# The order of channel mix, transform, turns and weight signs in the layers of a spectral network

### What is the reference?

```python
def spectral_conv(x, w1, w2):
    x_ft = jnp.fft.rfft2(x)
    out_ft = jnp.zeros(...)
    out_ft = out_ft.at[:, :, :M1, :M2].set(jnp.einsum('bixy,ioxy->boxy', x_ft[:, :, :M1, :M2], w1))
    out_ft = out_ft.at[:, :, -M1:, :M2].set(jnp.einsum('bixy,ioxy->boxy', x_ft[:, :, -M1:, :M2], w2))
    return jnp.fft.irfft2(out_ft, s=(h, w))
...
for i in range(LAYERS):
    x1 = spectral_conv(h, w1, w2)                     # 12 x 12 modes, 32 x 32 channels each
    x2 = jnp.einsum('bchw,oc->bohw', h, conv_w[i])    # the channel mix
    h = x1 + x2 + conv_b[i]
    h = layer_norm(h, ln_g[i], ln_b[i])               # over the channels
    if i < LAYERS - 1: h = gelu(h)
```

### What was edited?

PE, in the layers: the channel mix of the second unit, `conv(k, 1, True)`, goes ahead of the transform along w, `fwd_w`. ACT: the two sign activations into wslot, one for each of two weight slots, are no longer issued together after slot k = 1; the second goes after slot k = 2. They no longer raise a semaphore of their own, and POOL's wait counts only the sign activations of `w_raw`. DVE, in the layers: the turns of w and z go between the two scalings instead of behind both, and the sum of the second unit goes ahead of the turn of the modes.

```diff
@@ pool, add_weights
-                then(pool, "w_scaled", 3 * done + 2 + second)
+                then(pool, "w_scaled", 2 * done + 1 + second)
@@ tensor, body
+                    if front in MIXED:
+                        conv(k, 1, True)
                     if k == 1 and back2 in STORED and both:
                         fwd_w(n - 2, 2 * i + 2, 0)
-                    if front in MIXED:
-                        conv(k, 1, True)
@@ scalar
-            def sign_w1(l, rnd, o, slots):
+            def sign_w1(l, rnd, o, slot):
                 done = l * ROUNDS + rnd
                 wait(act, "w_raw", 128 * done + 128)
                 wait(act, "w_zero", l + 1)
-                for slot in slots:
-                    last = af(wslot[:, 0:M * M, slot, o].rearrange("p m o -> p o m"), w1_raw[:, :, :], ACT.Copy,
-                              scale=c_sign[:, slot:slot + 1])
-                last.then_inc(s["w_scaled"], 1)
+                af(wslot[:, 0:M * M, slot, o].rearrange("p m o -> p o m"), w1_raw[:, :, :], ACT.Copy,
+                   scale=c_sign[:, slot:slot + 1])
...
                         if slots is not None and k == 1:
-                            sign_w1(ph, q - 8, bass.ds(4 * q - 8 * 4 if slots[0] == 0 else 4 * q - 16 * 4, OCH), slots)
+                            sign_w1(ph, q - 8, o, slots[0])
                             sign_w2(ph, q - 8, slots[0], 0)
+                        if slots is not None and k == 2:
+                            sign_w1(ph, q - 8, o, slots[1])
@@ vector, body
                         if fresh is not None:
                             normed(2 * (4 * m + kn) + wh, 2 * m + kn // 2, kn, wh)
+                        if wh == 0 and both:
+                            if k == 0:
+                                turn_w(n - 2, 1, ps_s)
+                            if k == 1:
+                                turn_z(n, 1, ps_s)
+                            if k == 2:
+                                turn_w(n - 1, 0, ps_s)
+                            if k == 3 and nxt in MIXED:
+                                turn_z(n + 1, 0, ps_s)
...
                     if both:
-                        if k == 0:
-                            turn_w(n - 2, 1, ps_s)
-                        if k == 1:
-                            turn_z(n, 1, ps_s)
-                        if k == 2:
-                            turn_w(n - 1, 0, ps_s)
-                        if k == 3 and nxt in MIXED:
-                            turn_z(n + 1, 0, ps_s)
                         if visit is not None:
                             mix(*visit, ps_y)
                     if front is not None:
                         sums(unit, k, 0)
+                        sums(unit + 1, k, 1)
                         if k == 1 and both:
                             turn_modes(n - 2)
-                        sums(unit + 1, k, 1)
```

More of the change, by code:

```diff
@@ L1226, in body @@
                     af(bias_now[:, :], bias_row[:, bass.ds(32 * ph, 32)], ACT.Copy, scale=float(HH * WW)).then_inc(s["bias_ready"], 1)
+                if slots is not None:
+                    o = bass.ds(4 * q - 8 * 4 if slots[0] == 0 else 4 * q - 16 * 4, OCH)
                 for k in range(4):
@@ L1287, in body @@
                     if slots is not None and k == 1 and front in STORED:
-                        sign_w1(ph, q - 8, bass.ds(4 * q - 8 * 4 if slots[0] == 0 else 4 * q - 16 * 4, OCH), slots)
+                        sign_w1(ph, q - 8, o, slots[0])
                         sign_w2(ph, q - 8, slots[0], 0)
+                    if slots is not None and k == 2 and front in STORED:
+                        sign_w1(ph, q - 8, o, slots[1])
             take_x(0)
```

### Where does the old version spend its time?

The page is one execution under the profiler, slowest core; times in us unless marked ns, Lnnn a source line. Parts: engine busy times, 40 slices in busy tenths (PEclk is TensorE's granted clock), DMA queues, the critical chain, the costliest instruction groups (busy, mean ns, idle before and its releaser), DMA issues.

```text
span 5487.0 us, 134840 instructions
## 1 busy us (share of the span) xinstructions
PE 5000.8 (91%) x43556; PEld 2893.2 (53%) x43556; DVE 3809.8 (69%) x7702; ACT 3861.7 (70%) x6261; POOL 893.9 (16%) x1359
## 2 busy tenths in 40 slices
PE   5888889999999999999999999999999999768777
PEld 2444557666767666777666744433333333334433
DVE  4877889888989788998888955554555555354454
ACT  5899877888767888777887766677777777523333
POOL 0134221333122333222332210000000000000000
PEclk9999999999999999999999999999999999878888
DMA  1334467677777676776677732311111111000000
GB/s 63 135 139 152 149 197 240 225 235 234 238 234 237 224 237 229 244 243 232 229 232 231 243 106 73 66 52 47 53 54 47 54 52 47 14 4 4 8 8 4
DMA packets 222595, 756.33 MB, mean 138 GB/s; under 512 B 74033, under 2 KB 113202, under 8 KB 156730
## 3 DMA queue, kind: packets, MB, share of 16 engines
q1 hardware_dynamic: 175162, 632.45, 33.7%
q0 software_dynamic: 47104, 119.60, 8.8%
HBM read 397.49 MB, written 354.42 MB: 137 GB/s over the span
## 4 chain that ended last, share of the span: by engine, by line
PE 61%; ACT 13%; DVE 13%; issue 9%; DMA 1%; ACTq 1%; SPq 1%; DVEq 1%; POOL 0%; POOLq 0%
PE ps_t L1030 8%; PE ps_y L924 8%; PE ps_t L936 6%; PE ps_f L924 5%; PE ps_t L945 4%; PE ps_y L916 4%; PE ps_f L1015 4%; ACT big L1174 3%; PE ps_s L901 2%; PE ps_t L1039 2%; PE ps_y L1000 2%; ACT big L1190 2%; ACT wslot L1209 2%; ACT big L1183 2%; DVE big L1335 2%
## 5 line engine op out<-in xcount | busy, mean ns | idle before, releaser
L1354 DVE TENSOR_REDUCE big<-big 128x16 f32<-128x512 f32 x1280 | 850.5, 674 | 677.2 <-ACT big L1174 674.1
L1174 ACT ACTIVATE big<-ps_y 128x512 f32<-128x512 f32 x892 | 545.8, 612 | 469.0 <-PE ps_y L924 415.0
L1347 DVE TENSOR_TENSOR big<-big 128x512 f32<-128x512 f32 x1280 | 840.2, 687 | 33.0 <-DVE big L1376 18.8
L1190 ACT ACTIVATE big<-ps_t,g_now 128x512 f32<-128x512 f32 x1024 | 822.1, 803 | 8.6 <-PE ps_t L936 8.5
L936 PE MATMUL ps_t<-ident,big 128*128 128x128 f32 x5120 | 801.1, 280 | 23.9 <-DVE big L1347 20.8
L924 PEld LDWEIGHTS ps_y<-conv_now,big 128*128 128x128 f32 x5088 | 616.3, 191 | 362.6 <-issue 362.6
L1183 ACT ACTIVATE big<-ps_t 128x512 f32<-128x512 f32 x1024 | 632.9, 618 | 167.4 <-PE ps_s L961 107.1
L936 PEld LDWEIGHTS ps_t<-ident,big 128*128 128x128 f32 x5120 | 581.7, 143 | 261.7 <-issue 215.3
L924 PE MATMUL ps_y<-conv_now,big 128*128 128x128 f32 x5088 | 717.0, 284 | 0.0
L945 PE MATMUL ps_t<-ident,big 128*128 128x128 f32 x4096 | 639.3, 279 | 85.2 <-ACT big L1183 81.7
L945 PEld LDWEIGHTS ps_t<-ident,big 128*128 128x128 f32 x4096 | 473.5, 143 | 234.5 <-issue 135.0
(11 more groups left out here) (197 smaller groups left out, 7623.6 us busy)
## 6 DMA issues: line engine op xcount, KB each, us to landing
hstore<-big SPq DMA_DIRECT2D x256, 1024.0 KB, 4.2
big<-hstore SPq DMA_DIRECT2D x256, 1024.0 KB, 5.3
xmodes<-x_out SPq DMA_DIRECT2D x128, 312.0 KB, 4.4
y_kt<-ymodes SPq DMA_DIRECT2D x512, 78.0 KB
ymodes<-y_st POOLq DMA_DIRECT2D x192, 144.0 KB, 5.7
ymodes<-y_st POOLq DMA_DIRECT2D x64, 192.0 KB, 5.4
mix_room<-xmodes POOLq DMA_DIRECT2D x32, 336.0 KB, 7.4
mix_room<-xmodes POOLq DMA_DIRECT2D x64, 168.0 KB, 8.9
```

Source lines behind the costliest of these rows:

```text
L1174: af(y_sq[wh], of[:, wh, :], ACT.Square).then_inc(s["sq_done"], 1)
L1190: af(h_new[k // 2][:, at:at + 512], ps_t1[:, :], ACT.Identity if kind == "stem" else ACT.Gelu, bias=g_now[:, 1:2], scale=g_now[:, 0:1]).th ...
L1347: v_.tensor_tensor(groups(y_sb[2 * k + wh]), groups(y_sb[2 * k + wh]), rstd[:, k // 2, at:at + 16].unsqueeze(2).to_broadcast([128, 16, 32] ...
L1354: v_.tensor_reduce(ss[:, k // 2, at:at + 16], groups(y_sq[wh]), AX.X, ALU.add).then_inc(s["ss_done"], 1)
```

### What were the times without the change?

| | |
|---|---|
| median of three runs | 5481.34 us |
| the profiled execution, its time and its span | 5488.68 us, 5487.0 us |
| PE busy in the span | 5000.8 us, 91% |
| ACT busy | 3861.7 us, 70% |
| DVE busy | 3809.8 us, 69% |
| POOL busy | 893.9 us, 16% |
| mean granted TensorE clock | 0.963 |

### What happened to the run time?

The kernel now needs 0.51% more time.

The changed kernel took 5515.07 us, median of four runs (5508.42 to 5516.75), against 5481.32 us before (median of four): ratio 1.0051, 95% interval 1.0039 to 1.0063. It is 34 us slower. The profiled execution has a span of 5513.3 us.

What follows compares the result with a forecast made beforehand. PE was taken to limit the layers' preparing groups after the change. Gains of 48 us there, 5 in mixing groups and 3 in the stem took 56 from 5481, about 5425 us; predicted 5427, range 5400 to 5462.

Steps and rivals of the forecast that it cites:

- the change takes nothing away; it reorders: Inner layers: reordering gives PE work where it waited and ACT its squares earlier, by at least 0.8 us.
- The rival named in the prediction: DVE, all 96 groups: early turns wait for PE, delaying second scaling and sums 0.3 us each; 5510 us; slower 0.05.
- Half of the signs moves to a later place of the same block, which is no longer for it.: ACT in the layers' preparing groups: splitting the 2.4 us of signs leaves the block without idle time no longer.
- PE's wait of 0.5 us: Preparing groups of the layers: PE waits for the activation copying turned pixels, said to come from 2.4 us of signs.
- The closed block of ACT: ACT in a preparing group of the layers: a stretch of 12.7 us said to show no idle time.
- The stem, put at some 3 us of gain: Sixteen preparing groups of the stem, ACT busy 92%: the spread signs gain some 3 us.
- PE's wait of 0.8 us for the turn of z: Preparing groups, before the transform along w: turning z after only one scaling gives PE work during this 0.8 us.
- ACT's idle time of 1.38 us for the second channel mix: Preparing groups, before ACT's block: earlier squares gain at most until this 1.38 us of idling is gone.
- what the prediction counted on: 48 preparing groups of the layers: period falls 1.0 us to 23.3 us, PE about 97.5% busy; 48 us in all.
- The mixing groups, expected to gain 5 us: Mixing groups of the layers: of PE's 1.2% idle time, 0.1 us each is gained, 5 us in all.

### Why was the prediction wrong?

The prediction was 5427 us, 5400 to 5462, and faster with a chance of 0.89; measured were 5515.07 us, slower.

**The main cause.** The second sum was put ahead of the modes' turn, and the turn so came to hang on the square of the second unit. DVE works in program order, and the buffer that the turn reads is the one that PE overwrites at the start of the next slot. PE waited 94.5 us for it in the layers of the changed kernel, 0.9 to 1.0 us in each of 96 groups; before, no such wait shows. With only that one line put back, the changed kernel took 5451.92 us instead of 5515.07. With only that line moved in the kernel before, it took 5604.41 us instead of 5481.68. This is shown from both sides.

**The step that failed: "the change takes nothing away; it reorders", from which the prediction took it that PE's idle time would only shrink.** Each moved operation was judged by the wait that it would end. None was judged by the buffer that it frees. The sums' order got no term in the sum at all, though the order before left the turn enough time. In the timelines PE has work for 1.0 us between the end of the transform along w and the transform along h where the channel mix goes first (2489.31 to 2490.34), and for 1.9 us where it goes second (2500.15 to 2502.04), while the turn with its hand-overs takes 1.3. The channel mix put first made this gap short; the sum put first made the turn late. Even with the sum put back behind the turn, 27.1 us of waiting for the turn remained.

**The rival named in the prediction was the wrong one.** It feared that the turns of w and z between the two scalings would wait for PE and hold back DVE, 0.3 us in a group. These turns are a gain: with them put back behind both scalings the changed kernel took 5536.3 us, 21 us more; and of two kernels with the signs split and all else as before, the one with these turns between the scalings took 5457.94 us, the other 5485.32. The mechanism was the right kind (an operation that waits holds back what stands behind it on DVE), attached to the wrong pair.

**"Half of the signs moves to a later place of the same block, which is no longer for it."** Wrong, by 0.3 us in a preparing group of the layers: with the signs alone split, these groups lost 14.8 us together. In their timeline the first square of the third slot starts 0.93 us behind the activation ahead of it instead of 0.67, as it has to wait for PE's channel mix, and that is most of the 0.3 us; the second sign activation then stands ahead of the fourth slot's work. The prediction also laid PE's wait of 0.5 us, for the activation that copies the turned pixels, to the 2.4 us of signs in one piece. The wait did stand behind the signs, but splitting them only moved it behind the second part: 22.6 us in the layers, where it had been 26.5. The closed block of ACT was also read a little too long: it is 12.1 us, as the last 0.56 us of the 12.7 are idle. What the split costs once the channel mix goes first was not measured by itself.

**The stem, put at some 3 us of gain.** The direction was right, the size was off: 20.6 us. The term left out is TensorE's clock, which the split brought from 0.91 to full speed in the stem's preparing groups (in the window from 400 to 500 us); the last section has the rows.

**What was right, and what was luck.** PE's wait of 0.8 us for the turn of z is gone (37.9 us in the layers), and ACT's idle time of 1.38 us for the second channel mix fell to 0.26. With the sums' order put back, the preparing groups take 23.87 us on average instead of 24.33. That is half of what the prediction counted on: it had 23.3 us, with PE busy 97.5%, and PE was busy 96.0% of the window from 1900 to 2000 us, as it still waited 0.28 us for the turn of the modes and 0.46 us for the copying activation in each. The mixing groups, expected to gain 5 us, lost 4.0. That kernel's 5451.92 us lie inside the predicted range, but by luck: its layers gained 18 us where 53 were predicted, and its stem 21 us where 3 were.

### What carries over to other kernels?

For every operation that is moved behind another, ask who waits for its buffer, and whether that reader or writer has as much work ahead of it as the move adds. Here it paid to let the operation that empties a shared PSUM buffer go ahead of the one on its engine that had to wait for another engine. Test a change of several reorderings part by part: here the turns between the scalings were worth 21 to 27 us, and the sums' order cost 63 us with the channel mix first and 123 us with it second, so a part has no price apart from the others.

### What did the runs show of the hardware?

In the stem of the kernel before, TensorE's granted clock fell from full speed to half (2.4 to 1.2 GHz) after waits of PE of 1.52 and 0.74 us close together. Timeline of PE there:

```profile
320.29 1.13 PE L890 MATMUL ps_y<-big 49*128 49x512 f32 x4
322.93 0.63 PE L945 MATMUL ps_t<-ident,big 128*128 128x128 f32 x4 [1.52 <-ACT big L1183]
323.60 0.63 PE L936 MATMUL ps_t<-ident,big 128*128 128x128 f32 x4
324.97 1.11 PE L945 MATMUL ps_t<-ident,big 128*128 128x128 f32 x4 [0.74 <-ACT big L1183]
...
326.87 2.08 PE L890 MATMUL ps_y<-big 49*128 49x512 f32 x4
```

The windows of that stretch give the granted clock, column PEclk:

```profile
322.00:324.00 2.00, 1.03 (x8) 0.84 (x8) 2.00 (x3) 2.00 (x5) 0.83 (x2) 1.00 0.00 0
324.00:326.00 2.00, 1.26 (x8) 1.02 (x6) 1.90 (x4) 2.00 (x5) 0.61 (x1) 0.55 0.00 0
326.00:328.00 2.00, 2.00 (x9) 1.04 (x7) 1.67 (x2) 1.99 (x5) 1.22 (x1) 0.50 0.73 303
...
330.00:332.00 2.00, 1.98 (x25) 1.61 (x21) 1.00 (x2) 0.56 (x2) 0.00 (x0) 0.74 0.46 140
```

Four products of L890 took 2.08 us instead of 1.13. The group with this stretch took 24.25 us, at a mean clock of 0.86; the one ahead of it, at full clock throughout, 22.10. With only the signs split, the wait at the first place was 0.48 us instead of 1.52, the clock stayed at 1.00, and the first fifteen of the stem's preparing groups took 22.0 us each. At full clock the groups of the two kernels thus differ by only 0.1 us, while the first fifteen of the kernel before took 16.6 us more in all than fifteen of 22.10. So most of the stem's gain is the clock's, by this comparison of groups of one trace; it was not isolated in a run of its own. The Trainium skill ("TensorE: Matmul & The Clock Gate", What's actually happening) says that a gate sets the array's clock to 1.2 or 2.4 GHz by how busy it has been of late. The rows agree: the clock halved right after the two waits, and the products then took nearly twice as long.
